# Edge stage of a four-layer graph network: attributes split into two fp16 parts during two aggregations, per-group order changed on TensorE

### What does this kernel compute?

```python
x_norm = _layernorm(x, ln_g, ln_b)
q = x_norm @ Wq.T + bq
k = x_norm @ Wk.T + bk
v = x_norm @ Wv.T + bv
dk = jax.nn.silu(edge_attr @ Wdk.T + bdk)      # edge_attr: 53125 x 64
dv = jax.nn.silu(edge_attr @ Wdv.T + bdv)
attn = jnp.sum(q[dst] * k[src] * dk, axis=1)
attn = jax.nn.silu(attn) * _cosine_cutoff(edge_weight)
msg = v[src] * dv * attn[:, None]
agg = jax.ops.segment_sum(msg, dst, num_segments=x.shape[0])
return x + agg @ Wo.T + bo
```

### Which lines change?

The edge stage no longer multiplies the attributes in fp32. During the first aggregation the attributes are read once for their peak, from which a power-of-two scale is made; during the second and third aggregation they are read again, scaled, split into a high and a low fp16 part by ScalarE and VectorE, and stored as 128 rows (64 high, 64 low). The edge stage loads those and makes three fp16 products per step: with the high part of the weights, with their low part, and one for the bias from a constant row. All four attribute products of a group come first and q is picked after them. The scaled one-hot matrix is made from a 0/1 matrix of VectorE times a weight on ScalarE. The four scatter products of a group go into up to four PSUM places, one per window, and one addition on VectorE and one copy on ScalarE move them to the totals. The multiplications of VectorE take two or four steps at once. Loops are unrolled over ten groups, and attributes are loaded five groups ahead instead of two. The smaller tables are stored and loaded in other forms.

The core of the diff (lines that were replaced are in the listing above):

```diff
+        if attr_peak:
+            @block.gpsimd
+            def _(pool):
+                def load(piece, slot):
+                    pool.dma_start(keep["attr_slots"][:, slot, :],
+                                   io["attr_t"][:, bass.ds(piece * PEAK_COLS, PEAK_COLS)]).then_inc(attr_in[slot], 16)
+                for slot in range(2):
+                    load(slot, slot)
+                with pool.Fori(1, PEAK_PIECES // 2) as r:
+                    for slot in range(2):
+                        pool.wait_ge(attr_seen, r * 2 + slot - 1)
...
+                        load(r * 2 + slot, slot)
...
+            def split_attr(c):
+                for r in range(2):
+                    for b in range(2):
+                        at = c * (4 * SPLIT_COLS) + (attr_split * SPLIT_PIECES + 2 * r + b) * SPLIT_COLS
+                        sp.dma_start(attr_raw[:, b, :], io["attr_t"][:, bass.ds(at, SPLIT_COLS)]).then_inc(attr_in[b], 16)
+                    for b in range(2):
+                        sp.wait_ge(attr_rest, c * 4 + 2 * r + b + 1)
...
+                        at = c * (4 * SPLIT_COLS) + (attr_split * SPLIT_PIECES + 2 * r + b) * SPLIT_COLS
+                        for part, (of, done) in enumerate(((attr_high, high_stored), (attr_low, low_stored))):
+                            for half in range(2):
+                                sp.dma_start(
+                                    io["attr_parts"][part * ATTR:(part + 1) * ATTR,
+                                                     bass.ds(at + half * (EDGES_P // 2), SPLIT_COLS)],
+                                    of[half * ATTR:(half + 1) * ATTR, b, :]).then_inc(done[b], 16)
             def move_chunk(c):
+                if attr_split is not None:
+                    split_attr(c)
...
+                    if attr_peak:
+                        for piece in range(PEAK_PIECES // CHUNKS):
+                            dve.wait_ge(attr_in[piece % 2], j * (16 * PEAK_PIECES // CHUNKS) + (
+                                par * (PEAK_PIECES // CHUNKS // 2) + piece // 2 + 1) * 16)
+                            nc.vector.tensor_reduce(
+                                keep["attr_peaks"][:, bass.ds(j * (2 * PEAK_PIECES // CHUNKS) + par * (
+                                    PEAK_PIECES // CHUNKS) + piece, 1)], keep["attr_slots"][:, piece % 2, :], AX.X,
+                                ALU.max, apply_absolute_value=True).then_inc(attr_seen, 1)
+                    if attr_split is not None:
+                        for r in range(2):
+                            for b in range(2):
+                                dve.wait_ge(low_stored[b], j * 128 + (2 * par + r) * 32 + 1)
+                                dve.wait_ge(attr_rounded, j * 8 + par * 4 + 2 * r + b + 1)
+                                nc.vector.scalar_tensor_tensor(
+                                    attr_low[:, b, :], attr_raw[:, b, :], keep["attr_scale"][:, 0:1], attr_high[:, b, :],
+                                    ALU.mult, ALU.subtract).then_inc(attr_rest, 1)
                     dve.wait_ge(free, j * 2 + par + 1)
                     dve.wait_ge(summed, j * 2 + par + 2)
                     nc.vector.tensor_scalar(staged[:, 1, :], ps[:, par, 1, 0:CHUNK], shrink, None,
                                             ALU.mult).then_inc(out1, 1)
+            if attr_peak:
+                chain = Chain(dve, chain_sem)
+                dve.wait_ge(attr_seen, PEAK_PIECES)
+                chain(nc.vector.reduce_max(attr_scale.peak[:, :], keep["attr_peaks"], axis=AX.X))
+                nc.vector.nop().then_inc(attr_scale.peaked, 1)
+                attr_scale.on_vector(nc, dve, chain)
...
+                    if attr_split is not None:
+                        for r in range(2):
+                            for b in range(2):
+                                act.wait_ge(high_stored[b], j * 128 + (2 * par + r) * 32 + 1)
...
+                                act.wait_ge(attr_in[b], j * 64 + (2 * par + r) * 16 + 16)
...
+                                nc.scalar.activation(attr_high[:, b, :], attr_raw[:, b, :], ACT.Identity,
+                                                     scale=keep["attr_scale"][:, 0:1]).then_inc(attr_rounded, 1)
...
+                own(nc.vector.memset(bias_row[:, :], 0.0))
+                own(nc.vector.memset(bias_parts[:, :], 0.0))
+                own(nc.vector.memset(bias_row[0:2, :], BIAS_ROW))
+                own(nc.vector.tensor_scalar(less[:, :], keep["partition"][0:2, :], -1.0, None, ALU.mult))
+                dve.wait_ge(weights, 64)
+                own(nc.vector.tensor_scalar(bias[:, :], bias[:, :], keep["attr_scale"][0:2, 0:1], 1.0 / BIAS_ROW,
+                                            ALU.mult, ALU.mult))
+                own(nc.vector.tensor_reduce(scale.peak[:, :], w[:, :], AX.X, ALU.max, apply_absolute_value=True))
+                own(nc.vector.tensor_reduce(bias_peak[:, :], bias[:, :], AX.X, ALU.max, apply_absolute_value=True))
+                own(nc.vector.tensor_tensor(scale.peak[0:2, :], scale.peak[0:2, :], bias_peak[:, :], ALU.max))
+                nc.vector.nop().then_inc(scale.peaked, 1)
+                low(0)
+                low(1)
+                scale.on_vector(nc, dve, own)
+                own(nc.vector.tensor_tensor(d_scale[:, :], keep["attr_scale"][:, 1:2], w_scale[:, 1:2], ALU.mult))
+                own(nc.vector.tensor_scalar(w_high[:, :], w[:, :], w_scale[:, 0:1], None, ALU.mult))
+                own(nc.vector.scalar_tensor_tensor(w_low[:, :], w[:, :], w_scale[:, 0:1], w_high[:, :], ALU.mult,
+                                                   ALU.subtract))
...
+            ps_m = sc.ps("ps_m", [P, G, D])
...
+                def load_attr(slot, at):
+                    for k in range(G):
+                        sp.dma_start(attr[:, slot * G + k, :], io["attr_parts"][:, bass.ds(at[k], P)]).then_inc(
+                            attr_in[slot], 16)
...
+                def step(g, m, at):
+                    if at is not None:
+                        sp.wait_ge(multiplied, g * G + (m + 1) * G)
...
+                        load_attr(m % RING, at)
...
+                with pool.Fori(0, LOOPS) as i:
+                    for m in range(BODY):
+                        turn, first = divmod(m, RING)
+                        pool.wait_ge(messaged, i * BODY + m + 1)
...
+                        if first == 0:
+                            nc.gpsimd.tensor_copy(src_now[:, turn, :], src_row[
+                                :, bass.ds(i * (BODY * G) + m * G, RING * G)]).then_inc(sources, 1)
+                            pool.wait_ge(sources, i * 2 + turn + 1)
...
+                        for k in range(G):
+                            step = first * G + k
                             nc.gpsimd.indirect_dma_start(
+                                kv[:, m % 2 * G + k, :], None, io["kv"],
+                                bass.IndirectOffsetOnAxis(ap=src_now[:, turn, step:step + 1], axis=0),
+                                bounds_check=NODES_P - 1).then_inc(gathered[m % 2 * G + k], 16)
...
+                def make(i, m, value):
+                    g = i * BODY
+                    turn, slot = divmod(m, RING)
+                    pe.wait_ge(attr_in[slot], i * (BODY // RING * 16 * G) + (turn + 1) * (16 * G))
...
+                    for k in range(G):
+                        pe.wait_ge(activated, g * G + m * G + k + 1)
...
+                        nc.tensor.matmul(ps_d[:, k, :], attr[:, slot * G + k, :], w_high[:, :], start=True, stop=False)
+                        nc.tensor.matmul(ps_d[:, k, :], attr[:, slot * G + k, :], w_low[:, :], start=False, stop=False)
+                        nc.tensor.matmul(ps_d[:, k, :], bias_row[:, :], bias_parts[:, :], start=False,
                                          stop=True).then_inc(multiplied, 1)
+                    base = window_of(value)
+                    pe.wait_ge(paired, g * 2 + 2 * m + 2)
...
+                    pe.wait_ge(picks, g + m + 1)
...
+                    for k in range(G):
+                        at = base if k == 0 else nc.s_assert_within(
+                            base + steps_on(value, k), 0, NODE_TILES - 1,
+                            skip_runtime_bounds_check_because="the chip counted these windows itself")
                         for part in range(2):
+                            last = nc.tensor.matmul(
+                                ps_q[:, k // 2, k % 2, :], pick[:, m % 2 * G + k, :],
+                                q_parts[:, bass.ds(at, 1), part, :].rearrange("p a f -> p (a f)"),
                                 start=(part == 0), stop=(part == 1))
+                        if k % 2:
+                            last.then_inc(q_picked, 1)
+                def scatter(g, m, value):
+                    pe.wait_ge(copied, g + m + 1)
...
+                    pe.wait_ge(messaged, g + m + 3)
...
```

(144 more changed lines are left out.)

410 lines of the change are left out of this document (202 added, 208 removed).

### What does the profiler show before the change?

The page is one execution under the profiler, slowest core; times in us unless marked ns, Lnnn a source line. Parts: engine busy times, 40 slices in busy tenths (PEclk is TensorE's granted clock), DMA queues, the critical chain, the costliest instruction groups (busy, mean ns, idle before and its releaser), DMA issues. The chain is left out here.

```text
span 2388.7 us, 45231 instructions
## 1 busy us (share of the span) xinstructions
PE 1884.4 (79%) x8943; PEld 1129.6 (47%) x8944; DVE 1393.7 (58%) x3768; ACT 936.4 (39%) x2303; POOL 550.8 (23%) x627
## 2 busy tenths in 40 slices
PE   4766666995996599798577999899898999765984
PEld 2444443553554355454344555555555555442553
DVE  8766775005203500177676888888888888753006
ACT  2155654000100100032016777778777777611000
POOL 1000000000000100000106555556555565410001
PEclk7556667997998799899798999999999999978997
DMA  2000001655104300322335666666666666585614
GB/s 87 4 1 0 0 0 55 197 157 182 54 21 126 115 22 29 102 88 66 98 118 155 183 177 175 176 173 179 180 176 180 172 182 176 155 283 154 204 51 141
DMA packets 227814, 286.32 MB, mean 120 GB/s; under 512 B 23848, under 2 KB 192112, under 8 KB 227763
## 3 DMA queue, kind: packets, MB, share of 16 engines
q1 hardware_dynamic: 186499, 147.61, 20.4%
q0 software_dynamic: 41280, 138.31, 19.6%
HBM read 224.80 MB, written 61.02 MB: 120 GB/s over the span
## 5 line engine op out<-in xcount | busy, mean ns | idle before, releaser
L1498 PE MATMUL edge_ps_d<-edge_w,edge_attr 65*128 65x512 f32 x880 | 444.8, 629 | 84.8 <-DMA edge_attr<-attr_t 83.4
L1477 POOL DMA_INDIRECT edge_kv<-kv,edge_src_now x440 | 459.7, 1045 | 201.1 <-issue 105.3
L814 PE MATMUL agg_sums<-first_adj,agg_parts 128*128 x2400 | 418.4, 337 | 54.7 <-DVE agg_parts L768 54.7
L814 PEld LDWEIGHTS agg_sums<-first_adj,agg_parts 128*128 128x128 f16 x2400 | 236.1, 99 | 237.8 <-issue 73.4
L1498 PEld LDWEIGHTS edge_ps_d<-edge_w,edge_attr 65*128 65x128 f32 x880 | 158.3, 198 | 233.0 <-issue 229.6
L1606 DVE SCALAR_TENSOR_TENSOR edge_prod<-edge_ps_q,all_q_scale,edge_kv 128x256 f32<-128x256 f32 x440 | 202.8, 478 | 99.8 <-DMA edge_kv<-kv,edge_src_now 96.9
L1549 ACT ACTIVATE edge_d_kv<-edge_ps_d 128x512 f32<-128x512 f32 x440 | 233.9, 600 | 38.5 <-PE edge_ps_d L1498 37.4
L1524 PE MATMUL edge_ps_m<-edge_message,edge_hot 128*128 128x256 f32 x880 | 218.9, 393 | 5.3 <-DVE edge_message L1619 5.3
L1524 PEld LDWEIGHTS edge_ps_m<-edge_message,edge_hot 128*128 128x128 f32 x880 | 175.0, 199 | 82.1 <-issue 61.7
L621 ACT ACTIVATE first_adj<-build_part 128x1200 f32 x136 | 159.3, 1171 | 120.5 <-PE build_part L654 98.4
L1629 DVE TENSOR_TENSOR edge_total<-edge_total,edge_ps_m 128x256 f32 x440 | 181.0, 411 | 26.3 <-PE edge_ps_m L1524 25.0
(11 more groups left out here) (268 smaller groups left out, 1983.9 us busy)
## 6 DMA issues: line engine op xcount, KB each, us to landing
adj_copy<-first_adj SPq DMA_DIRECT2D x8, 2500.0 KB, 9.9
second_adj<-adj_copy SPq DMA_DIRECT2D x6, 2500.0 KB, 10.0
edge_attr<-attr_t SPq DMA_DIRECT2D x440, 32.5 KB
edge_dst_all<-dst_place SPq DMA_DIRECT2D x110, 128.0 KB, 4.0
agg_t<-agg_staged SPq DMA_DIRECT2D x64, 200.0 KB, 1.9
agg_raw<-x SPq DMA_DIRECT2D x75, 128.0 KB, 2.1
gcn_agg<-agg_t SPq DMA_DIRECT2D x75, 128.0 KB, 2.1
edge_kv<-kv,edge_src_now POOLq DMA_INDIRECT x440, 4.6
```

The lines of the kernel that those rows point to most:

```text
L814: last = nc.tensor.matmul(ps[:, par, h, 0:CHUNK], parts[:, s, part, h * P:(h + 1) * P], adj[:, s, bass.ds((j * 2 + par) * CHUNK, CHUNK)], ...
L1477: nc.gpsimd.indirect_dma_start(kv[:, k, :], None, io["kv"], bass.IndirectOffsetOnAxis(ap=src_now[:, k:k + 1], axis=0), bounds_check=NODES_ ...
L1498: nc.tensor.matmul(ps_d[:, k % G, :], attr[:, k, :], w[:, :], start=True, stop=True).then_inc(multiplied, 1)
```

### How long did it take before?

| | before |
|---|---|
| median of 3 runs | 2385.84 us (2383.21 to 2388.03) |
| profiled execution: time / span | 2390.31 us / 2388.7 us |
| granted TensorE clock, mean | 0.875 |
| busy in the span: PE / DVE / ACT / POOL | 1884.4 / 1393.7 / 936.4 / 550.8 us |
| edge stage: first attribute product to last scatter product | 1261.7 to 2084.1 us |

### What was predicted before the run?

The prediction took the k and v buffer loop to bound the edge stage: 77 us gained there, less 15 us for aggregations and 7 us for scale and weight chains, gave -55 us, 2330 us expected, range 2260 to 2385 us.

### Did it help?

Run time went up by 5.1%.

The changed kernel takes 2506.19 us (median of 4 runs, 2505.00 to 2510.66), the kernel before 2386.82 us (4 runs, 2383.21 to 2388.03): a ratio of 1.0506, 95% interval 1.0488 to 1.0524. It is 119 us slower, where 55 us less had been forecast.

What follows compares the result with a forecast made beforehand.

Steps and rivals of the forecast that it cites:

- I allow 15 us for three aggregations: Peak and split passes beside TensorE's 17 us chunks, a serial chain in the queue that moves the chunk: 15 us added.
- its way to slower: Split chain exceeds the chunk in both aggregations, 80 us, while gathers keep the loop at 7.2 us: about 2450 us.
- the loop of the gathers: Edge stage: buffers of k and v set the pace; two groups fall from 15.0 to about 13.3 us, giving 77 us.
- A copy on GpSimd that falls away: Edge stage: one copy and its wait on GpSimd, about 0.9 us, fall away in four groups of five.
- The 0.8 us that the forecast left for VectorE: Edge stage: the rest of the fall from 15.0 to 13.3 us for two groups, from VectorE's work behind the last gather.
- the estimate of 4.2 to 4.8: Edge stage: VectorE's work behind the last gather, in us, where 4.7 us and a wait for its place stood.
- TensorE's products: Edge stage: 444.8 us of fp32 become 290 us of fp16, about 0.22 us each; 5.8 us a group, under the loop.
- Chains for scales and weights: The chains that make scales and weights: 7 us added.
- the forecast sum: Edge stage gives back 77 us, against 15 us for three aggregations and 7 us for scales and weights: -55 us.

### Why was the prediction wrong?

**The main cause.** The kernel is 119 us slower (2506.19 against 2386.82 us) because splitting the attributes lengthened the second and third aggregation by 57 and 86 us. Both transfers in and transfers out of the split were put into SyncE's queue, between a chunk's store and the next, as two rounds of load, rounding and store: 9.7 us each, 22.7 us for a chunk with its own store, where TensorE needs 16.9. What had piled up in the queue held the next stage back by 30.3 us more after the last sum of the second aggregation. In the third aggregation the load of the relation counts, which the chunk's last product needs, stood behind the split, and a chunk took 28.1 us instead of 18.6. With the split left out both aggregations were back within 2 us of before (154.8 and 170.5 us); with the split kept and only its loads issued by GpSimd the whole kernel took 2384.25 us, 122 us less than the change as made.

**The step that failed: "I allow 15 us for three aggregations".** The prediction saw that the splits are a serial chain in the queue that also moves the chunk, named a chain longer than the chunk as its way to slower (80 us, 2450 us), and did not add the chain up. The trace of the kernel before had what it takes: a chunk's two stores took 0.9 us to issue and about 3 us until the queue went on, and loads of 128 KB landed in 2.1 us. With 16 more stores at 0.45 us each and two rounds of about 4 us (0.9 to issue two loads, 2.1 to land, some 1 us to round) this comes to about 19 us, an estimate, but already more than TensorE's 17. The stores took 0.66 us each, the loads were larger, and the chain measured 22.7 us. The other thing not seen was the load of the counts behind it. The term measured 143.5 us where 15 were allowed. The one way to slower that the prediction named is the one that came: the chain exceeded the chunk in both aggregations, and a group of the edge stage took 7.15 us, near the 7.2 named there. Its price was 80 us; it cost 143.5. VectorE's 17.98 us of idle time in a chunk was read as room for the split; it is room on VectorE, not in SyncE's queue.

**Edge stage: the mechanism right, the size half.** The prediction took the loop of the gathers as the pace: messages free the buffers of k and v, four gathers are issued, land and are used, two groups later. With five sets of buffers instead of two the stage fell from 786.7 to 678.8 us, so the loop did set it. It expected 15.0 us for two groups to fall to 13.3 and the stage to give 77 us; the loop in the trace takes 14.0 us, the average of the stage is 14.3, and it gave 35.7 us. In the loop in the trace two terms were off. A copy on GpSimd that falls away was said to save 0.9 us. Before, the copy began 0.25 us after the messages ended and took 0.19, and the gather started 0.87 us later; after, the gather starts 0.87 us after the messages (1802.96 to 1803.83). The wait stayed, and 0.44 us were saved. And from the first to the fourth gather it now takes 4.21 us instead of 3.97, a term put at nothing. Together that is the missing 0.7 us. The 0.8 us that the forecast left for VectorE (15.0 less 0.9 less 13.3) came out: the rows of the last gather are used 4.06 us after its start instead of 5.04 (before, an addition that waited for TensorE stood ahead of them; now they wait 0.29 us for the rows), but the stretch behind it became no shorter. It was 4.84 us, just above the estimate of 4.2 to 4.8 and not under the 4.69 of before: what one wide message product of 1.22 us saves against four in 1.67, and one addition against three, goes to a second comparison of 0.41 us, the product of score and cutoff of 0.16 us, a wider product of q and k and a pause of 0.43 us ahead of the addition.

**TensorE's products: right, and worth little by themselves.** Three fp16 products of 512 columns a step follow each other at 0.22 us, as forecast, and TensorE went from 91% to 82% busy, 5.9 us a group where 5.8 were forecast. While the loop through two sets of buffers takes 14.3 us for two groups, that shortens nothing. They count once the loop is gone: with five sets a group took 6.2 us, less than the 6.8 us for which TensorE was busy in a group of the kernel before (91% of 7.48 us).

**Chains for scales and weights: 7 us allowed.** The stretch from q's scale to the first attribute product grew by 13.9 us, from 18.4 to 32.3, with a product and some 20 small operations on VectorE ahead of the loop.

**What the change is worth without the fault in the queue.** With only the loads issued by GpSimd the kernel took 2384.25 us where the kernel before took 2386.71, so the two are the same within the noise. In its profiled execution the edge stage took 42.6 us less than before, but the third aggregation took 16.6 us more, the stretch ahead of the edge stage 14.3 and the second aggregation 2.8. That time lies just inside the forecast range of 2260 to 2385 us, but not by the forecast sum.

### What carries over to other kernels?

Work put under a stage "where the engines are idle" has to fit in each queue it passes, not only in each engine: add up issue, landing and waits of one round, put them between the transfers that were there, and compare with the period of the stage. Keep loads that can run ahead in a queue of their own, and do not put a load that the next product needs behind a chain that waits. And where a loop through buffers sets the pace, faster engines give only what they cut from that loop. Here they gave 36 us, and three more sets of buffers on top of them 108; what the sets would give without the faster engines was not measured.

### What did the runs show of the hardware that I had not expected?

A pause costs TensorE more than its length. In the third aggregation after the change TensorE waits 5.5 to 6.8 us in each chunk but the first (16.4 us there). Windows view of the kernel after, 6.2 us from the end of a wait of 6.40 us on, and the 14.8 us behind them (PEclk is the third number from the end):

```profile
1000.00:1006.20 6.20, 6.17 (x16) 2.72 (x17) 0.57 (x1) 0.50 (x1) 0.00 (x0) 0.54 0.18 66
1006.20:1021.00 14.80, 14.80 (x89) 8.56 (x88) 2.38 (x4) 2.40 (x4) 0.00 (x0) 1.00 0.32 86
```

After the wait the granted clock is at its lower level, 1.2 GHz, for nearly all of the first stretch (0.54 of full speed on average), and later back at 2.4 GHz. The four products with the counts take 3.00 us instead of 1.61, and the chunk's 100 products 18.4 to 19.7 us instead of 17.09. The Trainium skill, page "TensorE: Matmul & The Clock Gate", section "HAM oscillation — how this bites in real kernels", describes this falling back of the clock at each wait for a transfer; the trace agrees. Of the 28.1 us of a chunk this accounts for the 1.4 us of the counts, since the slower 100 products end before the queue is through.

A store of 52 KB from 64 partitions occupies SyncE's queue for 0.66 us (eight in 5.27 us), against 0.45 us for each of a chunk's two stores of 200 KB; sixteen of them make 10.7 of the 22.7 us.
